# Softmax row sums as products of ones with the transposed probabilities, in a fused graph-network kernel on eight cores

**Profile.** The page is one execution under the profiler, slowest core; times in us unless marked ns, Lnnn a source line. Parts: engine busy times, 40 slices in busy tenths (PEclk is TensorE's granted clock), DMA queues, the critical chain, the costliest instruction groups (busy, mean ns, idle before and its releaser), DMA issues.

```text
span 358.9 us, 4893 instructions; the slowest of 8 cores (354.6 to 358.9 us)
## 1 busy us (share of the span) xinstructions
PE 314.3 (88%) x1611; PEld 222.9 (62%) x1611; DVE 222.1 (62%) x751; ACT 193.8 (54%) x424; POOL 86.9 (24%) x128
## 2 busy tenths in 40 slices
PE   2689999999889997999889999799988879978882
PEld 2656666666543345784567888586767645766742
DVE  2876877846568668232434555843266775799766
ACT  3066666665478845344552556453163156988740
POOL 0655676552000002000001010200020250045542
PEclk9999999999999999899999999899999988999997
DMA  6999100000000000000000000000000056400001
GB/s 172 297 297 337 65 0 1 3 0 0 0 2 0 1 0 1 2 0 0 2 0 0 0 3 0 2 0 0 2 2 0 2 124 132 97 3 0 3 3 58
DMA packets 4681, 14.43 MB, mean 40 GB/s; under 512 B 816, under 2 KB 1456, under 8 KB 4272
## 3 DMA queue, kind: packets, MB, share of 16 engines
q1 hardware_dynamic: 4656, 14.12, 13.9%
HBM read 10.45 MB, written 0.52 MB: 31 GB/s over the span
## 4 chain that ended last, share of the span: by engine, by line
PE 71%; DVE 15%; ACT 4%; issue 3%; POOL 3%; DMA 3%; SPq 0%; DVEq 0%; ACTq 0%; POOLq 0%
PE PS L1308 8%; PE PS L414 8%; PE PS L1293 8%; PE PS L1364 7%; PE PS L350 6%; PE PS L352 6%; PE PS L351 6%; PE PS L366 4%; PE PS L1377 3%; DMA X<-in_x 3%; DVE ST L306 2%; PE PS L1525 2%; POOL RSTD L320 2%; PE PS L1476 2%; PE PS L358 2%
## 5 line engine op out<-in xcount | busy, mean ns | idle before, releaser
L414 PE MATMUL PS<-powers 128*128 128x512 f32 x176 | 53.6, 436 | 7.5 <-DVE powers L471 4.0
L320 POOL TENSOR_TENSOR RSTD<-VE,MHALF 128x4 f32<-128x4 f32 (+2 forms) x26 | 28.4, 1092 | 116.4 <-DVE NMEAN L315 116.4
L414 PEld LDWEIGHTS PS<-powers 128*128 128x128 f32 x176 | 32.7, 196 | 20.0 <-issue 5.4
L350 PE MATMUL PS<-mats,hnL 128*128 128x512 f32 x88 | 41.7, 474 | 1.6 <-POOL hnL L744 1.4
L614 ACT ACTIVATE GA<-PS,GB 128x128 f32<-128x128 f32 (+3 forms) x72 | 27.4, 425 | 29.0 <-PE PS L1377 16.6
L351 PE MATMUL PS<-mats,hnH 128*128 128x512 f32 x88 | 35.0, 398 | 0.0
L352 PE MATMUL PS<-mats,hnH 128*128 128x512 f32 x88 | 35.0, 397 | 0.0
L339 ACT ACTIVATE hn<-XR,NBIAS,RSTD 128x128 f32<-128x128 f32 x56 | 22.9, 483 | 21.1 <-POOL NBIAS L329 21.1
L929 DVE BATCH_NORM_STATS2 bst<-H 128x6 f32<-128x512 f32 x32 | 20.6, 686 | 19.2 <-ACT H L570 19.2
L1293 PE MATMUL PS<-aggS,W 128*128 128x512 f32 x64 | 30.0, 593 | 0.0
L1308 PE MATMUL PS<-hr,W 128*128 128x512 f32 x64 | 28.8, 605 | 0.0
(11 more groups left out here) (245 smaller groups left out, 612.6 us busy)
## 6 DMA issues: line engine op xcount, KB each, us to landing
XR<-in_x SPq DMA_DIRECT2D x7, 512.0 KB, 15.7
W<-in_blocks SPq DMA_DIRECT2D x1, 3008.0 KB, 29.2
powers<-qk SPq DMA_DIRECT2D x12, 128.0 KB, 2.4
mats<-qk SPq DMA_DIRECT2D x12, 128.0 KB, 2.4
adjT<-in_adjT SPq DMA_DIRECT2D x1, 1024.0 KB, 6.3
adjN<-in_adjN SPq DMA_DIRECT2D x1, 1024.0 KB, 14.0
ROW<-in_rows SPq DMA_DIRECT2D x1, 704.0 KB, 20.7
X<-in_x SPq DMA_DIRECT2D x1, 512.0 KB, 9.3
```

What stands on the lines that cost most here:

```text
L320: g.tensor_tensor(ln_of(RSTD, j), ln_of(VE, j), MHALF[:, 0:LN_TILES[j]], ALU.pow).then_inc(ln_rstd, 1)
L350: t.matmul(ps, low[:, m, :], matH[:, m, :], start=start and m == 0, stop=False)
L414: last = t.matmul(bank(EIG[n % 2]), eig_src(s)[:, m, r * P:(r + 1) * P], eig_src(s)[:, m, :], start=m == 0, stop=m == NT - 1)
```

**Old kernel.**

| what | value |
|---|---|
| median of 3 runs | 361.35 us (360.88 to 361.49) |
| the profiled execution: its time, its span on the slowest core | 360.68 us, 358.9 us |
| spans of the eight cores | 354.6 to 358.9 us |
| granted TensorE clock of the cores, as a share of 2.4 GHz | 0.974 to 0.993 |
| busy: TensorE, VectorE, ScalarE, GpSimd | 314.3, 222.1, 193.8, 86.9 us |
| first transposes of probabilities, last ones (start) | 300.9 us, 339.5 us |
| chain that ended last, whole span: TensorE, VectorE, ScalarE | 71%, 15%, 4% |

**Computes.**

```python
q, k, v = x1 @ Wq, x1 @ Wk, x1 @ Wv             # each reshaped to (B, H, N, hd)
scores = einsum('bhnd,bhmd->bhnm', q, k) / sqrt(hd)
scores = where(adjacency > 0, scores, -1e9)
attn = softmax(scores, axis=-1)
o = einsum('bhnm,bhmd->bhnd', attn, v)          # back to (B, N, D)
o = o @ Wo + bo
x2 = layernorm(x1 + o, g2, be2)
m = gelu(x2 @ W1 + b1) @ W2 + b2
out = layernorm(x2 + m, g3, be3)
```

**Modification.** The sums are no longer taken by ScalarE's exponential. After the products with v, four times per 128 rows, TensorE multiplies a block of ones with the same transposed probabilities, which gives each head's row sums on 32 partitions, laid out as the output is; they go into the next 128 columns of the same PSUM bank. VectorE takes their reciprocal directly out of PSUM (128 columns) and multiplies. Gone are the reciprocal of 4 columns, the spreading copy, its transpose by TensorE and the copy by ScalarE. Both halves of the transposed probabilities are copied by one ScalarE instruction of 1,024 columns in every turn, and VectorE copies none. The projection of a tile moves from the odd turn after its products to the even turn after that, ahead of the next products.

```diff
 # ScalarE
-                        a.activation(SM[:, q % 3, h, :], SM[:, q % 3, h, :], ACT.Exp, bias=MN[:, q % 3, h:h + 1], scale=-1.0,
-                                     accum_out=SUM[:, q // 2, n % HEADS:n % HEADS + 1]).then_inc(at_e, 1)
+                        a.activation(SM[:, q % 3, h, :], SM[:, q % 3, h, :], ACT.Exp, bias=MN[:, q % 3, h:h + 1], scale=-1.0).then_inc(at_e, 1)
...
                 def attention():
                     for q in range(TURNS):
-                        if q % 2 == 1 and q >= 3:
-                            sums_kept(q // 2 - 1)
-
                         if q >= PT_TURNS:
                             act.wait_ge(at_pv, (q - PT_TURNS) // 2 + 1)
-                        for h in range(1 if q in KEPT_BY_DVE else 2):
-                            act.wait_ge(at_t, 2 * q + h + 1)
-                            a.activation(PT[:, q % PT_TURNS, h, :], bank(4 + h), ACT.Copy).then_inc(at_pa, 1)
+                        act.wait_ge(at_t, 2 * q + 2)
+                        a.activation(PT[:, q % PT_TURNS], PS[:, 4:6, :], ACT.Copy).then_inc(at_p, 1)
                         if q + 2 < TURNS:
                             exps(q + 2)
 # VectorE
-                def sums(tile):
-
-                    dve.wait_ge(at_e, HEADS * (tile + 1))
-                    step(v.reciprocal(RS[:, tile], SUM[:, tile]))
-                    if tile >= 2:
-                        dve.wait_ge(at_rt, tile - 1)
-                    v.tensor_copy(RB[:, tile % 2], RS[:, tile, :].unsqueeze(2).to_broadcast([P, HEADS, HD])).then_inc(at_rb, 1)
-
                 def output(tile):
 
-                    dve.wait_ge(at_rf, tile + 1)
+                    dve.wait_ge(at_pv, tile + 1)
                     if tile >= 2:
                         dve.wait_ge(q_wo, tile - 1)
+                    step(v.reciprocal(RF[:, tile % 2, :], bank(6 + tile % 2)[:, P:2 * P]))
                     v.tensor_tensor(oT[:, tile % 2, :], bank(6 + tile % 2)[:, 0:P], RF[:, tile % 2, :], ALU.mult).then_inc(at_o, 1)
...
                         if q % 2 == 1 and q >= 3:
                             output(q // 2 - 1)
-                        if q in KEPT_BY_DVE:
-
-                            dve.wait_ge(at_t, 2 * q + 2)
-                            if q >= PT_TURNS:
-                                dve.wait_ge(at_pv, (q - PT_TURNS) // 2 + 1)
-                            v.tensor_copy(PT[:, q % PT_TURNS, 1, :], bank(5)).then_inc(at_pd, 1)
-                        if q % 2 == 1:
-                            sums(q // 2)
-                        elif q >= 4:
+                        if q % 2 == 0 and q >= 4:
                             projected(q // 2 - 2)
 # TensorE
                 def probs_T(q):
                     pe.wait_ge(at_e, 2 * q + 2)
-                    probs_kept(pe, q)
+                    if q:
+                        pe.wait_ge(at_p, q)
...
                     for i in range(NT):
                         for h in range(HEADS):
                             head = slice(HD * h, HD * (h + 1))
-                            last = t.matmul(PS[head, 6 + tile % 2, 0:P], vT[:, k, i, head], PT[:, (2 * tile + h // 2) % PT_TURNS, h % 2, i * P:(i + 1) * P],
-                                            start=i == 0, stop=i == NT - 1)
+                            t.matmul(PS[head, 6 + tile % 2, 0:P], vT[:, k, i, head], PT[:, (2 * tile + h // 2) % PT_TURNS, h % 2, i * P:(i + 1) * P],
+                                     start=i == 0, stop=False)
+                        for h in range(HEADS):
+                            head = slice(HD * h, HD * (h + 1))
+                            last = t.matmul(PS[head, 6 + tile % 2, P:2 * P], ones[:, head], PT[:, (2 * tile + h // 2) % PT_TURNS, h % 2, i * P:(i + 1) * P],
+                                            start=False, stop=i == NT - 1)
                     last.then_inc(at_pv, 1)
-
-                def sums_T(tile):
-                    pe.wait_ge(at_rb, tile + 1)
-                    t.transpose(bank(6 + tile % 2)[:, P:2 * P], RB[:, tile % 2].rearrange("p h e -> p (h e)"), ident).then_inc(at_rt, 1)
...
                         probs_T(q)
+                        if q % 2 == 0 and q >= 4:
+                            projection(q // 2 - 2)
                         if q % 2 == 0 and q >= 2:
                             weighted(q // 2 - 1)
-                            sums_T(q // 2 - 1)
-                        if q % 2 == 1 and q >= 3:
-                            projection(q // 2 - 1)
+                    projection(TILES - 2)
                     first_layer_T(0)
                     weighted(TILES - 1)
-                    sums_T(TILES - 1)
                     projection(TILES - 1)
                     first_layer(0)
```

More of the change, by code:

```diff
@@ L90 @@
 PT_TURNS = 4
-KEPT_BY_DVE = [q for q in range(TURNS) if q % 2 == 1]
 def build(nc, d, out):
@@ L197, in build @@
         MN = sb("MN", [P, 3, 2])
-        SUM = sb("SUM", [P, TILES, HEADS])
-        RS = sb("RS", [P, TILES, HEADS])
         PT = sb("PT", [P, PT_TURNS, 2, NODES])
-        RB = sb("RB", [P, 2, HEADS, HD])
         RF = sb("RF", [P, 2, P])
@@ L287, in build @@
             sem(f"p_{n}") for n in ("xp", "xpF", "wc", "mul", "x1", "t", "x1F", "proj", "hi", "lo", "v", "vc"))
-        at_s, at_m, at_e, at_t, at_pd, at_pa, at_pv, at_rb, at_rt, at_rf, at_o, q_wo, q_z, q_aff, q_mul, q_x2 = (
-            sem(f"at_{n}") for n in ("s", "m", "e", "t", "pd", "pa", "pv", "rb", "rt", "rf", "o", "wo", "z", "aff", "mul", "x2"))
+        at_s, at_m, at_e, at_t, at_p, at_pv, at_o, q_wo, q_z, q_aff, q_mul, q_x2 = (
+            sem(f"at_{n}") for n in ("s", "m", "e", "t", "p", "pv", "o", "wo", "z", "aff", "mul", "x2"))
         q_last = sem("q_last")
@@ L476, in dve_blocks @@
                     dve_block(dve, n)
[L478 to L484, removed]
         with nc.Block() as block:
@@ L692, in exps @@
                         act.wait_ge(at_m, n + 1)
-                        a.activation(SM[:, q % 3, h, :], SM[:, q % 3, h, :], ACT.Exp, bias=MN[:, q % 3, h:h + 1], scale=-1.0,
-                                     accum_out=SUM[:, q // 2, n % HEADS:n % HEADS + 1]).then_inc(at_e, 1)
-                def sums_kept(tile):
-                    if tile >= 2:
-                        act.wait_ge(at_o, tile - 1)
-                    act.wait_ge(at_rt, tile + 1)
-                    a.activation(RF[:, tile % 2, :], bank(6 + tile % 2)[:, P:2 * P], ACT.Copy).then_inc(at_rf, 1)
+                        a.activation(SM[:, q % 3, h, :], SM[:, q % 3, h, :], ACT.Exp, bias=MN[:, q % 3, h:h + 1], scale=-1.0).then_inc(at_e, 1)
                 def attention():
                     for q in range(TURNS):
-                        if q % 2 == 1 and q >= 3:
-                            sums_kept(q // 2 - 1)
                         if q >= PT_TURNS:
                             act.wait_ge(at_pv, (q - PT_TURNS) // 2 + 1)
-                        for h in range(1 if q in KEPT_BY_DVE else 2):
-                            act.wait_ge(at_t, 2 * q + h + 1)
-                            a.activation(PT[:, q % PT_TURNS, h, :], bank(4 + h), ACT.Copy).then_inc(at_pa, 1)
+                        act.wait_ge(at_t, 2 * q + 2)
+                        a.activation(PT[:, q % PT_TURNS], PS[:, 4:6, :], ACT.Copy).then_inc(at_p, 1)
                         if q + 2 < TURNS:
@@ L718, in feedforward @@
                         a.activation(hF[:, k, :], bank(ff_bank(k, 0)), ACT.Copy).then_inc(m_xF, 1)
-                        if k == 0:
-                            sums_kept(TILES - 1)
                         for h in range(2):
@@ L1518, in weighted @@
                     k = tile // NT
-                    probs_kept(pe, 2 * tile + 2)
+                    pe.wait_ge(at_p, 2 * tile + 2)
                     if tile >= 2:
@@ L1561, in first_layer_T @@
                     else:
-                        probs_kept(pe, TURNS)
+                        pe.wait_ge(at_p, TURNS)
                     pe.wait_ge(q_x2, min(NT * (k + 1), TILES - 1))
```

**After the run.** The edit cost 1.9% of the run time.

The changed kernel took 367.76 us (median of 4 runs, 367.05 to 368.62) against 361.32 us; the ratio is 1.0188, with a 95% interval of 1.0169 to 1.0206. It is 6.4 us slower; 3.4 had been forecast. A few executions of these kernels ran in a slower state of the chip, at a lower granted clock; every time and ratio here leaves them out.

The account below looks back on a forecast made before the run. TensorE was taken as almost the limit in attention: a tile of 4.97 us work plus 0.62 waiting, 5.59 against 5.18, cost 2.9 us over seven tiles; with the end, 364.7 us, about 3.4 slower, range 361.6 to 367.2.

Parts of the forecast that it names:

- the end: End of the attention: last tile's products with ones add 0.75 us, its copy some 0.3, the lost ScalarE copy gives part back.
- a new wait takes the place of the old one: TensorE before an even turn's transposes: waits for ScalarE's copy (1.09 us) behind one pair of scores (0.47), idle 0.62 us.
- the forecast for the other side: Wide copy done before TensorE needs the banks: tile 4.97 us, seven tiles save 1.5, end gives back 0.7, time 360.5 us.
- the prediction's sum of its own work: TensorE in one tile: two turns of transposes, two pairs of scores, two sets of products, a projection without wait: 4.97 us.
- the sum of a tile: One attention tile: TensorE's own work 4.97 us plus 0.62 idle for the copy, 5.59 us, 0.41 more than before.

**Why the prediction was right in direction and wrong in size.**

The change made the kernel 1.88% slower (367.76 us against 361.32); 364.7 us had been predicted, with a range up to 367.2.

**Main cause.** A tile of the attention went from 5.18 to 5.97 us because TensorE pays 0.87 us a tile for the products with ones, and because the wait that the change removes comes back as another of the same length. TensorE used to idle 0.73 us a tile until VectorE had made the projection's input; now it idles 0.80 us until ScalarE has emptied the two banks of transposed probabilities. The products and that wait follow one another in a ring, a chain of waits that closes from tile to tile, so each adds its full length. The rise of 0.79 us is made up of 0.87 for the products, less 0.26 for the transpose of the sums that went, 0.07 for the longer wait, and 0.11 net for work that changed its place: transposes and scores 0.19 longer each, the projection 0.27 shorter. The six tiles from turn 2 to turn 14 lost 4.2 us in the trace, less than six times 0.79, because two early ones had taken 5.37 and 5.52 us before; the end lost another 2.6. With three quarters of the products with ones left out a tile fell by 0.65 us, and the time to 361.8 us, 0.44% above before.

**That a new wait takes the place of the old one was right; that it stands alone was not.** The argument was that the copy of two banks has only a pair of scores to hide behind. That is what the trace shows. But the forecast for the other side, 360.5 us if the copy were in time, assumed that nothing else stood there. With ScalarE copying each bank by itself, as soon as it was filled, the wait for the copy vanished and the tile fell only to 5.63 us (365.8 us), since the projection then waited for VectorE's masks and its reciprocal. Only with the reciprocal replaced by a plain copy too (the division left out) was the tile 5.11 us and the time 360.9 us, the same as before within the interval. Without any wait TensorE is full, at 5.11 us where the prediction's sum of its own work gave 4.97, and the products with ones have used up what the 0.73 us of idleness could give.

**The first failing step is the sum of a tile: 5.59 us forecast, 5.97 measured.** It came from adding pieces read where TensorE was already streaming. Transposes: 1.76 forecast, 1.95 measured, since those that start after a wait take 1.06 instead of 0.89. The copy: 1.09 forecast, 1.25 measured, 1.03 of work and 0.22 of handovers on its two sides, which had not been counted. The scores on the ring: 0.47 forecast, 0.66 measured. The rows show where this comes from: what stands first behind the products starts its weight load after a gap of 0.20 us. Before, that was the transpose of the sums (first line); in the changed kernel it is the scores (second line).

```profile
323.09 0.14 PEld L1531 LDWEIGHTS PS<-W,RB 128*128 128x128 f32 x1 [0.20 <-issue]
326.98 0.30 PEld L1458 LDWEIGHTS PS<-mats 96*128 96x128 f32 x2 [0.20 <-issue]
```

So of the 0.26 us that the forecast struck off with that transpose, some 0.2 stayed. In the kernel without waits, too, a pair of scores took 0.66 us behind the products and 0.47 behind transposes. Against that the products took 1.89 instead of 2.02, and the projection 0.22 instead of 0.25. The net is 0.38 us a tile. For seven tiles the forecast was 2.9 us; over the seven from turn 0 to turn 14 the trace shows 4.5.

**The second is the end: 0.5 us net forecast, 2.6 measured.** The prediction expected the reciprocal of 128 columns to fit beside TensorE's work. In the tiles of the changed kernel it does, behind the longer wait for the copy: with a plain copy in its place the tile kept 5.97 us. In the last two tiles there is nothing left for it to fit beside, and the projection of the tile before the last, which stands ahead of the last products, now has to wait for its reciprocal. So two reciprocals of 0.97 us lie on the chain, and the products with ones of two tiles, where the forecast's sum for the end had those of one and no reciprocal. By this count the two steps are 1.6 and 2.1 us short, so neither is the lesser one.

**What was thought of and played no part.** The kernel before with the wide copy alone took 360.5 us against 360.6: there the wait for VectorE, the projection and the scores covered it. And the later projection was no mistake beside the wide reciprocal: with the projection put back the kernel took 375.4 us, with a wait of 1.72 us a tile for VectorE.

**What to carry to other kernels.**

Ask of a wait that a change removes what other work it covered: here the wait before the projection, with the projection and the scores behind it, was long enough to hide a copy of 1.0 us, and with the later projection that cover was gone. When an engine is nearly full in a stage (TensorE was busy 20.74 of 24 us before the change) and waits in only one place, adding work to it in order to take that wait away pays only if the added work is shorter than the wait and no second wait of the same length stands behind it. When adding up a ring, count each handover and the first instructions after a wait as terms of their own, do not strike off with a piece the gap that the next one will inherit, and price the last tiles separately, because little is left to cover their waits.

**What the runs showed of the hardware.**

The reciprocal of 128 columns by 128 partitions out of PSUM took 955 ns, that of 4 columns out of SBUF 168, and a plain copy of 128 columns out of PSUM, in the kernel that had it in place of the reciprocal, 287: by my estimate the reciprocal takes some 6.3 ns a column ((955 - 168) / 124, taking the two sources as alike), so it is dear only when wide. The Trainium skill, on the page "VectorE: DVE Perf Modes" (section "First, the fixed hardware budget"), says that the reciprocal is an iterative divide with a repeat count of 8. It gives no time; 955 ns beside the 287 of a copy of the same shape agree with a step that is repeated.

The second output of the exponential was nearly free: two exponentials with row sums held ScalarE 1.41 us in the kernel before (322.78 to 324.19), without them 1.32 to 1.33 in the changed one, although each read of the sums shows as 0.19 us of busy time.

Where the projection was put back, TensorE idled 1.72 us in every tile of 6.97. In the attention of that trace the granted clock fell on every core, on seven of them once and on core 7 twice, from 1.00 to 0.50, that is from 2.4 to 1.2 GHz. On the slowest core it was at 0.50 from 341.4 to 344.8 us: eight product instructions then took 0.43 us in place of 0.22 in the chain. In the changed kernel, with 0.80 us of idleness a tile, the clock stayed at 1.00 through the tiles on all eight cores, and in the kernel before, with 0.73, it did so too. Why it fell in that one tile and not in those before it, no run here shows.
